# First unit's beginning in a new order, the logits' correction one unit earlier

**Profiler page.** One profiled execution on the slowest core, in us unless ns is written; L12 is line 12 of the kernel. 1 busy time (PEld: TensorE's weight loads), 2 busy tenths in 40 slices (PEclk: granted clock), 3 DMA queues, 4 the chain that ended last, 5 costly groups with the idle time before them and its releaser, 6 DMA issues.

```text
span 737.7 us, 9945 instructions
## 1 busy us (share of the span) xinstructions
PE 727.9 (99%) x4134; PEld 601.0 (81%) x4134; DVE 517.1 (70%) x501; ACT 356.1 (48%) x442; POOL 19.8 (3%) x37
## 2 busy tenths in 40 slices
PE   9999999999999999999899999999999999999997
PEld 7888888888888888887788888888888888888885
DVE  5798466758675776589979996663678756895422
ACT  6489658154655765445634543234244442463221
POOL 0001010001010010000000000000000000000000
PEclk9999999999999999999999999999999999999999
DMA  9536944588455848868577803270038103300230
GB/s 328 238 128 215 320 165 157 208 275 279 121 203 194 263 135 293 280 221 296 204 268 241 311 4 142 87 256 1 17 131 309 58 1 143 142 2 0 91 142 3
DMA packets 30941, 126.76 MB, mean 172 GB/s; under 512 B 4592, under 2 KB 4784, under 8 KB 23728
## 3 DMA queue, kind: packets, MB, share of 16 engines
q1 hardware_dynamic: 21648, 109.33, 42.0%
q10 hardware_dynamic: 9248, 16.80, 6.2%
HBM read 105.04 MB, written 37.78 MB: 194 GB/s over the span
## 4 chain that ended last, share of the span: by engine, by line
PE 92%; DVE 4%; DMA 1%; issue 1%; SPq 1%; ACT 0%; DVEq 0%
PE main L902 29%; PE main L904 29%; PE main L903 29%; PE lgp L951 2%; DMA wl6f<-wB 1%; PE lgp L964 1%; PE spare L964 1%; PE main L975 0%; DVE bc L1032 0%; SPq L501 0%; DVE x3f L1032 0%; DVE x3r L1032 0%; DVE x1r L1032 0%; DVE x8f L1032 0%; DVE wl6f L1032 0%
## 5 line engine op out<-in xcount | busy, mean ns | idle before, releaser
L1032 DVE TENSOR_TENSOR s<-s,main 128x512 f32<-128x512 f32 x72 | 48.6, 683 | 69.2 <-PE main L904 69.2
L1032 DVE TENSOR_TENSOR u<-u,main 128x512 f32<-128x512 f32 x36 | 24.1, 682 | 33.9 <-PE main L904 33.9
L760 ACT ACTIVATE s<-main 128x512 f32<-128x512 f32 x36 | 20.7, 594 | 49.7 <-PE main L904 28.2
L785 ACT ACTIVATE rows<-rows 128x512 f32<-128x512 f32 x16 | 10.0, 632 | 65.7 <-DVE rows L1032 65.7
L1032 DVE TENSOR_TENSOR u<-s,main 128x512 f32<-128x512 f32 x32 | 21.7, 684 | 26.3 <-PE main L904 26.1
L721 ACT ACTIVATE rows<-rows,nm 128x1024 f32<-128x1024 f32 x32 | 36.9, 1153 | 1.0
L719 ACT ACTIVATE rows<-rows 128x1024 f32<-128x1024 f32 x32 | 33.5, 1047 | 2.3 <-DMA rows<-x 2.1
L785 ACT ACTIVATE s<-s 128x512 f32<-128x512 f32 x24 | 15.0, 630 | 38.8 <-DVE s L1032 38.8
L785 ACT ACTIVATE u<-u 128x512 f32<-128x512 f32 x24 | 15.0, 628 | 36.3 <-DVE u L1032 36.3
L1032 DVE TENSOR_TENSOR rows<-s,main 128x512 f32<-128x512 f32 x16 | 10.8, 686 | 22.0 <-PE main L904 22.0
L903 PE MATMUL main<-x7r,wh2r 128*128 128x512 f32 x48 | 18.7, 389 | 0.0
(11 more groups left out here) (646 smaller groups left out, 2375.5 us busy)
## 6 DMA issues: line engine op xcount, KB each, us to landing
rows<-x SPq DMA_DIRECT2D x32, 512.0 KB, 4.5
out<-x SPq DMA_DIRECT2D x31, 512.0 KB, 10.2
H_d<-u ACTq DMA_DIRECT2D x32, 256.0 KB, 5.0
bc<-mv_d SPq DMA_DIRECT2D x8, 512.0 KB, 4.4
H_d<-s ACTq DMA_DIRECT2D x16, 256.0 KB, 4.5
rows<-w SPq DMA_DIRECT2D x8, 512.0 KB, 4.6
rows<-xh_d SPq DMA_DIRECT2D x16, 256.0 KB, 5.3
w2f<-w2T SPq DMA_DIRECT2D x2, 2048.0 KB, 10.1
```

What stands on the lines that cost most here:

```text
L760: eng.activation(s1[:, j, :], bk, ACT.Copy).then_inc(s_pa, 1)
L785: eng.activation(c, c, ACT.Silu).then_inc(s_sl, 1)
L1032: return eng.tensor_tensor(o, a, b, op)
```

**Timings so far.**

| what | before |
|---|---|
| time, median of 3 | 739.27 us |
| the profiled execution, its time / span | 739.49 us / 737.7 us |
| TensorE busy | 727.9 us, 99% of the span |
| VectorE busy | 517.1 us, 70% |
| ScalarE busy | 356.1 us, 48% |
| granted TensorE clock, mean | 0.996 |
| chain that ended last, TensorE's share | 92% |

**Reference program.**

```python
xn = layernorm(x)
# attention part (s)
gate = sigmoid(xn @ gate_w + gate_b); u_g = xn * gate
u_mean = mean(u_g, axis=1)
d_eff = d + (u_mean @ d_lr_u @ d_lr_v) / 4
G = cumprod(tanh(a)); s = c * (G * cumsum(b * u_g / G_safe)) + d_eff * u_g
# feed-forward part (g)
probs = softmax(xr @ wr.T)                # 8 experts
routes, indices = top_k(probs, 2); gates = routes / sum(routes)
h = silu(xr @ w1.T); h = silu(h @ w3.T); h = h @ w2.T
for k in range(2):
    out = out.at[indices[:, k]].add(gates[:, k:k+1] * h)
result = x + s * silu(out)
```

**Change tried.** In unit 0 the first piece of the first product runs all four high x high matmuls first, then high x low, then low x high, each with its own wait. The second product runs piece by piece over all four tiles, where it ran tile by tile. The parts of the third product (i = 3) are made by halves of 1024 columns, ahead of the lists by place, and VectorE's order in the products behind it is changed. The sums of the router's weights are no longer made by VectorE and a matmul: the weights are loaded as one more row job, summed by ScalarE, stored, and loaded back to all partitions in unit 3. The logits' correction moves from unit 4, place (0, 1), to unit 3, place (4, 1). In units 4 and 5 the sum `x_sum(n, 3)` moves behind `low(n, 2)`. Row jobs and the places of the statistics move by some tiles.

```diff
-JOBS = [(u, r) for u in (2, 3, 0, 1) for r in range(KT)] + [("w1", r) for r in range(KT)]
+JOBS = [(u, r) for u in (2, 3, 0, 1) for r in range(KT)] + [("wr", 0)]
+JOBS += [("w1", r) for r in range(KT)]
...
+HALVES = (slice(0, 2), slice(2, 4))
...
+            elif w == 0 and i == 3:
+                on.wait_ge(s_wz, 2)
...
+            def sums_out():
+                job_done(on, JOBS.index(("wr", 0)))
+                eng.dma_start(sw_d, wrs[0:E, :]).then_inc(s_sws, 16)
+
+            def sums_back():
+                on.wait_ge(s_sws, 16)
+                eng.dma_start(sw[:, :], sw_d.rearrange("e o -> (o e)").partition_broadcast(P)).then_inc(s_swl, 16)
...
+                if of == "wr":
+                    eng.activation(buf[0:E, :], buf[0:E, :], ACT.Copy, accum_out=wrs[0:E, :]).then_inc(s_st2, 1)
...
+            def high3(e):
+                vacated(on, 0, "h3")
+                on.wait_ge(s_td, e + 1)
+                of = HALVES[e]
+                eng.activation(xr(0, "h3")[:, of, :], xf(0, "f")[:, of, :], ACT.Copy).then_inc(s_hq, 1)
+
+            def weights3(e):
+                on.wait_ge(s_sd, e + 1)
+                of = HALVES[e]
+                eng.activation(w_r(3, 0)[:, of, :], w_f(3, 1)[:, of, :], ACT.Copy).then_inc(s_wq, 1)
...
             for k in range(PIECES["a"]):
                 first_block("a", k)
                 first_weights("a", k)
-            for k in range(PIECES["c"]):
-                first_block("c", k)
-                first_weights("c", k)
+            first_block("c", 0)
+            first_weights("c", 0)
             for j in range(4):
                 evict(0, 0, j)
+            first_block("c", 1)
+            first_weights("c", 1)
+            for e in range(2):
+                weights3(e)
+            for e in range(2):
+                high3(e)
...
                 if n == 0:
-                    if at == (1, 0):
-                        weights(0, 3)
-                    if at == (1, 3):
-                        high(0, 3)
                     if at == (2, 0):
+                        weights(0, 4)
                         high(0, 2)
                         weights(0, 2)
                     if at == (2, 2):
                         high(0, 4)
-                    if at == (3, 0):
-                        weights(0, 4)
...
             def first_product(k):
-                part_in(on, "a", k)
                 xh, xl = xr(0, "h0"), xr(0, "l0")
                 wh, wl = w_r(0, 0), w_r(0, 1)
+                out_of = [main[bank[(0, 0, j)]][:, :] for j in range(4)]
+                js = [slice(j * P, (j + 1) * P) for j in range(4)]
+                if k == 0:
+                    on.wait_ge(s_xh0, PART[("a", 0)])
+                    on.wait_ge(s_wh0, PART[("a", 0)])
+                    for j in range(4):
+                        eng.matmul(out_of[j], wh[:, k, js[j]], xh[:, k, :], start=True, stop=False, skip_group_check=True)
+                    on.wait_ge(s_xo0, PART[("a", 0)])
+                    for j in range(4):
+                        eng.matmul(out_of[j], wh[:, k, js[j]], xl[:, k, :], start=False, stop=False, skip_group_check=True)
+                    on.wait_ge(s_wo0, PART[("a", 0)])
+                    for j in range(4):
+                        eng.matmul(out_of[j], wl[:, k, js[j]], xh[:, k, :], start=False, stop=False, skip_group_check=True)
+                    return
+                part_in(on, "a", k)
                 for j in range(4):
+                    ins = three(out_of[j], wh[:, k, js[j]], wl[:, k, js[j]], xh[:, k, :], xl[:, k, :], False, False)
+                    if k == 3:
+                        ins.then_inc(s_mm, 1)
...
+            def second_product(k):
+                xh, xl = xr(0, "h1"), xr(0, "l1")
+                wh, wl = w_r(1, 0), w_r(1, 1)
+                part_in(on, "c", k * PIECES["c"] // 4)
+                for j in range(4):
+                    bank_free(on, 0, 1, j)
                     js = slice(j * P, (j + 1) * P)
-                    ins = three(main[bank[(0, 0, j)]][:, :], wh[:, k, js], wl[:, k, js], xh[:, k, :], xl[:, k, :],
-                                k == 0, False)
+                    ins = three(main[bank[(0, 1, j)]][:, :], wh[:, k, js], wl[:, k, js], xh[:, k, :], xl[:, k, :],
+                                False, k == 3)
                     if k == 3:
                         ins.then_inc(s_mm, 1)
...
+                    if (n, i) == (0, 3):
+                        on.wait_ge(s_wz, k // 2 + 1)
+                        on.wait_ge(s_lz, k // 2 + 1)
...
+            for k in range(4):
+                second_product(k)
+            for t in range(7, len(TILES)):
                 n, p, j = TILES[t]
                 at = (p, j)
-                product(*tile_of(t))
+                if (n, p) != (0, 1):
+                    product(*tile_of(t))
                 if n == 0:
                     if at == (1, 3):
                         for b in "acbd":
                             logits(0, b)
-                        on.wait_ge(s_one, 1)
-                        on.wait_ge(s_sw, 1)
-                        eng.matmul(wr_sums, ones, wrs[:, :], start=True, stop=True).then_inc(s_wm, 1)
...
+            def difference(e):
+                for b in "bd":
+                    raw_in(on, 0, b)
+                of = HALVES[e]
+                tt(xf(0, "f")[:, of, :], xf(0, "d")[:, of, :], xf(0, "b")[:, of, :], ALU.subtract).then_inc(s_td, 1)
+
+            def low3(e):
+                on.wait_ge(s_hq, e + 1)
+                vacated(on, 0, "l3")
+                of = HALVES[e]
+                tt(xr(0, "l3")[:, of, :], xf(0, "f")[:, of, :], xr(0, "h3")[:, of, :].bitcast(F32),
+                   ALU.subtract).then_inc(s_lz, 1)
+
+            def weights_difference(e):
+                for s in s_w0["a"]:
+                    on.wait_ge(s, 16)
+                on.wait_ge(s_wl[5], wloads[(0, 5)])
+                of = HALVES[e]
+                tt(w_f(3, 1)[:, of, :], w_f(2, 1)[:, of, :], w_f(5, 1)[:, of, :], ALU.subtract).then_inc(s_sd, 1)
+
+            def low_weights3(e):
+                on.wait_ge(s_wq, e + 1)
+                of = HALVES[e]
+                tt(w_r(3, 1)[:, of, :], w_f(3, 1)[:, of, :], w_r(3, 0)[:, of, :].bitcast(F32), ALU.subtract).then_inc(s_wz, 1)
...
             def logits_normalized():
 
                 on.wait_ge(s_rt, 2 * NU)
-                on.wait_ge(s_wm, 1)
+                on.wait_ge(s_swl, 16)
                 on.wait_ge(s_mv, len(MV))
-                on.wait_ge(s_ln, LN[(GATE - 1, "d")])
                 for s in range(2 * RAW):
                     of = L[:, 4 * s:4 * s + 4, :]
                     mean, rstd = (mvu[:, s, 4 * e:4 * e + 4].unsqueeze(2).to_broadcast([P, 4, E]) for e in range(2))
-                    part_ = rest[:, 4 * s:4 * s + 4, :]
-                    link(tt(part_, mean, wr_sums.unsqueeze(1).to_broadcast([P, 4, E]), ALU.mult))
+                    part_ = piece(lg[:, 0:P], 32 * s, 4, E)
+                    link(tt(part_, mean, sw[:, :].unsqueeze(1).to_broadcast([P, 4, E]), ALU.mult))
                     link(tt(of, of, part_, ALU.subtract))
                     link(tt(of, of, rstd, ALU.mult))
...
-            w_sum(0, 3)
+            for e in range(2):
+                weights_difference(e)
+            for e in range(2):
+                low_weights3(e)
+            for e in range(2):
+                difference(e)
+            for e in range(2):
+                low3(e)
             for t in range(4, len(TILES)):
                 n, p, j = TILES[t]
                 at, m = (p, j), n + 1
                 if t > 4:
                     evict(*tile_of(t - 1))
                 if n == 0:
-                    if at == (1, 0):
-                        low_weights(0, 3)
-                    if at == (1, 1):
-                        x_sum(0, 3)
-                        sums_of_wr()
-                    if at == (1, 2):
-                        low(0, 3)
                     if at == (1, 3):
                         x_sum(0, 2)
                         w_sum(0, 1)
@@ -1378,12 +1458,13 @@
                     if at == (2, 2):
                         x_sum(0, 4)
                     if at == (2, 3):
+                        low(0, 4)
+                    if at == (3, 0):
+                        low_weights(0, 4)
+                    if at == (3, 1):
                         x_sum(0, 1)
-                    if at == (3, 0):
+                    if at == (3, 2):
                         w_sum(0, 4)
-                        low(0, 4)
-                    if at == (3, 1):
-                        low_weights(0, 4)
...
+                if n == GATE - 1 and at == (4, 1):
+                    logits_normalized()
...
-                if n in (GATE, L2) and at == (1, 0):
-                    x_sum(n, 3)
                 if at == (1, 1):
                     low(n, 2)
-                    if n not in (GATE, L2):
-                        x_sum(n, 3)
```

(104 more changed lines are left out.)

**Effect.** Faster: a run takes 0.86% less time than it did.

The changed kernel takes 732.85 us (median of four runs, 732.65 to 733.37) against 739.29 us for the kernel before (median of four, 738.48 to 740.18). The ratio is 0.9914, with a 95% interval of 0.9896 to 0.9931: 6.4 us less.

A forecast was written before the change was run, and what follows sets the result against it. TensorE, busy 99% of the span, sets the end, so only its idle time and slow stretches can be won. From 739.3 us, -4.75 (unit 4), -0.5 (beginning) and +0.3 (new wait) give 734.3 us, range 733.3 to 736.6.

The forecast's parts named there:

- The direction: Whole kernel: the change makes it faster, chance 0.90; same 0.05, slower 0.05.
- the main cause: Unit 4, third product: TensorE waits 3.00 us for x3r, which VectorE makes late behind the logits' correction and sum x8f.
- the main place: Unit 4, third product and the ten microseconds behind it: wait and lower clock both go, -4.75 us.
- the sum: Whole kernel: 739.3 - 4.75 - 0.5 + 0.3 = 734.3 us.
- The slow stretch: Unit 4, ten microseconds behind the x3r wait: granted clock 0.86 and 0.79 instead of 1.00, 1.75 us of work lost.
- Unit 0: The beginning: -0.5 us, including 0.16 us before the second product and 0.24 us for the router's weight-sum matmul and change-over.
- a new wait: Unit 0, third to sixth products: VectorE's tight order leaves under 1 us of slack in places; +0.3 us allowed.
- The start of the first product: Unit 0: the first matmul can hardly move, since the warming transposes end at 5.64 and it starts at 5.73.

**Why the prediction was right in its cause and too cautious in its sum.**

The forecast was 734.3 us with a range of 733.3 to 736.6; the kernel took 732.85 us, 0.45 us under the range, and 6.4 us less than the kernel before. The direction and the main cause were right, and the forecast of 4.75 us for the main place came out; what the sum left out is the ending.

**The main cause** is VectorE's low part of one operand in unit 4 (x3r), for which TensorE waited 3.00 us, in some executions with a slow stretch behind it. The change makes the logits' correction one unit earlier and the sum x_sum(4, 3) behind x3r, which takes 4.9 us out of VectorE's chain ahead of it (2.7 us and 2.2 us from start to start). With these two moves alone the kernel took 734.23 us against 739.02: 4.8 of the 6.4 us. The forecast for this place was 4.75 us, and TensorE's products come 4.88 us earlier there between the two profiles. The changed kernel with both moves undone took 737.9 us, 5.05 us more than with them. Each of the two is needed to be rid of the whole wait: with the correction alone put back it was 0.8 us, with the sum alone put back 0.3 us, against 3.0 us with both back. The Trainium skill, page "VectorE: DVE Perf Modes", section "The TRN2 errata — SBUF-src ops pay a fixed extra latency per instruction", gives (N + 151)/0.96 ns for an fp32 tensor_tensor add of N columns, by which 2.29 us is an estimate for one operation on 2048 columns; the trace agrees, with 2.28 to 2.29 us for x3r and the sum.

**The slow stretch was counted as certain, and it is not.** The forecast took 1.75 us from a granted clock of 0.86 and 0.79 in the ten microseconds behind the wait: TensorE, idle for 3.0 us, ran five matmuls at full clock and then eight that start 0.42 to 0.43 us apart instead of 0.23, the lower of its two levels, 1.2 instead of 2.4 GHz. That cost 1.6 us there. With all of the change but the two moves in unit 4 the same 3.0 us of idling was followed by clock 1.00 in the profiled execution. Ten runs of that kernel fall into three of 735.5 to 735.91 us, the profiled one among them, and seven of 737.59 to 738.93 us. So the clock does not fall in every execution; that it fell in most of the seven is likely and not shown. Without the wait the times of one kernel lie within 0.8 us (732.65 to 733.37 for the changed kernel), where those of the kernel before reached from 737.36 to 741.76 in one set of 13. Waits of 0.3 and 0.8 us were followed by clock 1.00, in one profile each. The Trainium skill, page "TensorE: Matmul & The Clock Gate", section "Why this matters for your kernels", warns that an idle gap of TensorE, if it is long enough, puts the clock back to the lower level; the profile before agrees (3.00 us idle, then the lower level), and the one without the two moves in unit 4 shows that a gap as long (3.02 us) need not do it.

**The step that failed is the sum: it had no term for the ending.** The forecast named unit 4 and unit 0 and put everything behind the start of the last matmuls at nothing. There the changed kernel won 0.8 us: from that start to the end of the span it takes 6.7 us instead of 7.5. In the kernel before, a packet of the instruction queue moves within the last two microseconds, ahead of the last output store's packets. The changed kernel has a slightly longer ScalarE program (446 counted instructions instead of 442), and the packet no longer falls there. That this is the cause was shown without the rest of the change: 12 empty ScalarE operations in unit 8, added to the kernel with the two moves of unit 4, took the packet out of the ending and shortened it from 7.5 to 6.7 us. The time was 733.02 us against 738.72 for the kernel before beside it, where without the empty operations it was 734.23 against 739.02: 0.9 us more won. It is an accident of program length and no merit of the change. With a term of -0.8 us the sum would have come to 733.5 us, and the range down to 732.5. The Trainium skill, page "Runtime: NRT & Kernel Launch", section "Instruction fetch mechanics", holds that the cost of fetching the next instructions is mostly hidden; here one fetch in the ending went with 0.8 us.

**Unit 0 won little, as forecast, though not by the same parts.** The forecast was 0.5 us won and 0.3 us lost to a new wait, 0.2 us in all. Between the two profiles unit 0 won 0.91 us: 0.45 us up to the router's logits (0.31 of it by the start of the second product, where the bank is free in time); 0.24 us for the matmul that is gone; 0.43 us at product 4, a wait that the forecast had overlooked, since the list of waits shows only 0.3 us of it, as "issue"; and then 0.2 us given back at the beginning of product 5, the new wait that was allowed for. These sizes are those of single executions: with the old beginning unit 1 began at 87.11, 86.90 and 86.33 us in three profiles, with the new one at 85.73 to 86.84 in five, and product 4 waited in two of the former three. By whole times the new beginning is worth less. Alone, it took 1.1 us off the kernel before (737.9 against 739.02), and 0.8 of that is the ending. With the moves of unit 4 alone the kernel took 734.23 us, 1.4 us more than the changed kernel, and again 0.8 is the ending; with the ending shortened too it took 733.02 us, 0.2 us more. So the new beginning is worth 0.2 to 0.6 us where 0.2 was forecast. The start of the first product, which was to move hardly at all, came 0.41 us earlier with its four high x high matmuls ahead, and won nothing: the piece's twelve matmuls took longer by the same amount and the second piece began at 8.59 us, where it began at 8.57 before. VectorE's new order behind the third product is worth nothing: with the old order put back alone the kernel took 732.92 us, and product 4 still began without a wait. ScalarE makes that product's high weights about 20 us earlier, which is the likely reason and was not run by itself.

**Still open** is why the changed kernel's first matmuls start 0.57 and 0.41 us apart, why the clock fell behind the 3.0 us wait in one profile and not in the other, and how one packet comes to cost 0.8 us. Of the last, 0.3 us can be seen: ScalarE issues the second of its two output stores 0.96 us after the first in the kernel before, and 0.68 us after it in the changed one.

**What to carry to other kernels.**

On a kernel whose first engine is 99% busy, look for the one wait that the list of waits names, follow the feeding engine's timeline back from its releaser, and add up what stands ahead of it without needing to: the largest part of this change was to move 4.9 us of such work, and either half by itself left a remainder of the wait (0.8 and 0.3 us of 3.0). Compare also the distances between the starts of equal groups of work: a loss of 0.43 us at one product stood in the list as 0.3 us, and as "issue". And put the ending into the sum as a term of its own: the last transfers, and whether a packet of the instruction queue falls among them. Here 12 more operations on one engine were enough to move it. Last, a part won in one pair of profiles (0.91 us in unit 0) can be worth less in whole times (0.2 to 0.6 us), so compare both.

**What was not expected of the hardware.**

- One packet of 8 KB of the instruction queue within the last two microseconds went with 0.8 us: 7.5 us from the last matmuls to the end of the span in the two profiles that have it, 6.6 to 6.7 us in the six that do not.
- A wait of 3.0 us was followed by eight matmuls 0.42 to 0.43 us apart in one profile and by none in another, of kernels that are alike in that place.
- Two operations of 1024 columns in place of one of 2048 cost VectorE little: 2.35 to 2.36 us a pair as listed in unit 0, against 2.28 to 2.29.
